# Reordered small jobs in an attention pipeline, and a value matrix folded into the output projection

**Trace summary.** How to read it: one execution, slowest core, us unless ns; L and a number is a source line. 1 busy time by engine, 2 the same in 40 slices (tenths; PEclk the granted TensorE clock), 3 DMA queues, 4 the chain that set the end, 5 groups by cost and what they waited for, 6 DMA issues and landing times.

```text
span 1047.9 us, 25247 instructions
## 1 busy us (share of the span) xinstructions
PE 942.3 (90%) x8128; PEld 694.0 (66%) x8128; DVE 776.8 (74%) x2232; ACT 690.0 (66%) x1680; POOL 569.8 (54%) x1033
## 2 busy tenths in 40 slices
PE   7878999999899989999999998988889899999897
PEld 6755666666666656666666666655456889998575
DVE  3468898998888878988888988976534357964464
ACT  2327777777767767767776776766566577776663
POOL 1535555677757767666766667764356144555000
PEclk9969999999999989999999999998899999999999
DMA  3233333333333223333233333332143133321721
GB/s 90 69 110 85 93 105 101 88 92 108 109 92 94 86 84 105 115 96 92 84 104 101 111 90 87 94 85 87 39 139 97 41 95 100 85 75 54 201 81 41
DMA packets 103753, 97.01 MB, mean 93 GB/s; under 512 B 11205, under 2 KB 95447, under 8 KB 99015
## 3 DMA queue, kind: packets, MB, share of 16 engines
q1 hardware_dynamic: 92535, 82.69, 28.1%
q0 software_dynamic: 4576, 9.42, 2.7%
q10 hardware_dynamic: 6512, 3.29, 1.3%
HBM read 67.78 MB, written 26.71 MB: 90 GB/s over the span
## 4 chain that ended last, share of the span: by engine, by line
PE 60%; DVE 15%; DMA 8%; issue 5%; ACT 5%; SPq 3%; POOL 3%; ACTq 1%; DVEq 0%; POOLq 0%
PE bank L678 10%; PE bank L656 7%; DVE arena L1272 6%; PE bank L645 6%; PE bank L813 5%; PE bank L888 5%; PE bank L802 5%; PE bank L633 5%; PE bank L878 4%; DMA big<-split_qk 2%; PE bank L739 2%; DMA arena<-sorted_tokens 2%; PE bank L694 2%; DMA big<-max_parts 2%; PE bank L726 1%
## 5 line engine op out<-in xcount | busy, mean ns | idle before, releaser
L1272 DVE TENSOR_REDUCE arena<-bank 128x2 f32<-128x512 f32 x512 | 349.0, 684 | 101.5 <-PE bank L656 97.5
L957 ACT ACTIVATE arena<-bank 128x512 f32<-128x512 f32 x512 | 303.2, 602 | 147.0 <-PE bank L645 146.7
L656 PE MATMUL bank<-big 72*128 72x256 bf16 x1024 | 203.4, 282 | 19.2 <-DMA big<-split_qk 11.1
L645 PE MATMUL bank<-big 75*128 75x256 bf16 x1024 | 198.8, 276 | 3.2 <-issue 1.6
L656 PEld LDWEIGHTS bank<-big 72*128 72x128 bf16 x1024 | 87.0, 101 | 98.5 <-issue 33.5
L678 PE MATMUL bank<-arena 128*32 128x256 f32 x2048 | 141.5, 395 | 0.5 <-ACT arena L957 0.5
L1702 POOL DMA_INDIRECT moe_out<-arena x71 | 70.4, 991 | 86.3 <-DVE arena L1450 84.4
L645 PEld LDWEIGHTS bank<-big 75*128 75x128 bf16 x1024 | 98.8, 98 | 23.6 <-issue 6.1
L1087 ACT ACTIVATE arena<-bank,arena 128x128 f32<-128x128 f32 x284 | 81.0, 369 | 33.8 <-PE bank L878 33.8
L678 PEld LDWEIGHTS bank<-arena 128*32 128x32 f32 x2048 | 54.8, 112 | 50.0 <-issue 26.0
L633 PE MATMUL bank<-ident,arena 128*128 128x128 f32 x448 | 79.4, 284 | 5.5 <-DVE arena L1358 1.3
(11 more groups left out here) (198 smaller groups left out, 1847.7 us busy)
## 6 DMA issues: line engine op xcount, KB each, us to landing
big<-split_qk SPq DMA_DIRECT2D x192, 192.0 KB
split_qk<-arena SPq DMA_DIRECT2D x64, 192.0 KB, 2.3
arena<-sorted_tokens SPq DMA_DIRECT2D x71, 64.5 KB, 1.9
res<-in_x SPq DMA_DIRECT2D x32, 128.0 KB, 4.3
arena<-mod_rows SPq DMA_DIRECT2D x64, 64.0 KB, 2.9
arena<-mod_rows SPq DMA_DIRECT2D x32, 128.0 KB, 3.1
big<-in_w SPq DMA_DIRECT2D x16, 256.0 KB, 5.1
big<-moe_out SPq DMA_DIRECT2D x8, 512.0 KB, 7.0
```

The source lines that it names most:

```text
L645: last = pe.matmul(exp_bank[h % 2][:, k * S:(k + 1) * S], k_all[0:ALL_ROWS, buf, h, k * P:(k + 1) * P], q_all[0:ALL_ROWS, buf, h, :], star ...
L656: last = pe.matmul(max_bank[h % 2][:, q * S:(q + 1) * S], q_all[0:QK_ROWS, buf, h, q * P:(q + 1) * P], k_all[0:QK_ROWS, buf, h, :], start= ...
L957: act.activation(probs[:, probs_slot(t, slot), :], exp_bank[slot % 2][:], ACT.Exp, scale=ATT_SCALE).then_inc(exp_done, 1)
L1272: dve.tensor_reduce(neg_max[:, slot // HALF, :, slot % HALF], max_bank[slot % 2][:].rearrange("p (q k) -> p q k", q=TPB), AX.X, ALU.max, n ...
```

**Timings so far.**

| what | value |
|---|---|
| time, median of 3 | 1057.96 us |
| the profiled execution: its time, its span | 1049.66 us, 1047.9 us |
| busy over the span: TensorE, VectorE, ScalarE, GpSimd | 90%, 74%, 66%, 54% |
| from 300 to 500 us (pipeline): TensorE busy | 183.26 of 200 us |
| the same: VectorE, ScalarE, GpSimd | 172.01, 143.23, 136.99 us |
| the same: granted TensorE clock, DMA share | 0.97, 0.34 |
| shares of the chain that ended last: TensorE, VectorE, DMA | 60%, 15%, 8% |

**Computes.**

```python
mod = (silu(c) @ wmod).reshape(32, 6, 1, 128)
sa, ca, ga, sb, cb, gb = mod[:, 0], ...        # ga, gb: kept away from zero
h = layernorm(x) * (1 + ca) + sa
# linear attention
q = softmax(h @ Wq, axis=-1)
k = softmax(h @ Wk, axis=-2)
v = h @ Wv
ctx = einsum('bnd,bne->bde', k, v) / sqrt(8)
y = einsum('bnd,bde->bne', q, ctx) / 128
x = x + ga * (y @ Wo + bo)
h = layernorm(x) * (1 + cb) + sb
x = x + gb * ffn(h)      # softmax attention of 16 heads of 8, then experts
```

**Patch.** Order: the transposes of the softmax attention's context (`ctx_T`) and their copy go ahead of the FRONT work in slot 7, the product of the small context with the output matrix (`lin_m`) goes from slot 12 to slot 11, and GpSimd's counts for the routing from slot 7 to slot 10. Folding: the product of value and output matrix is made once, and the context product takes the normalised rows instead of the values; the scale (1 + ca) is put on when the context is copied, and the part of the shift sa is a bias row by batch, which is written to memory with the other modulations and loaded with ga. The value rows and their copy fall away. In the set-up ScalarE's first exponential goes ahead of its DMA issues, the modulations are stored by SyncE, and the shared weights are issued at the end of turn 1.

```diff
-    ("qv", FRONT, 4), ("k", FRONT, 5), ("qk_T", FRONT, 7), ("ctx_T", BACK, 7), ("att_out", BACK, 8),
-    ("lin_ctx", FRONT, 10), ("max_T_lo", MAX, 10), ("lin_m", FRONT, 12), ("h_T", NORM, 12), ("moe_in_T", BACK, 13),
+    ("q", FRONT, 4), ("k", FRONT, 5), ("ctx_T", BACK, 7), ("qk_T", FRONT, 7), ("att_out", BACK, 8),
+    ("lin_ctx", FRONT, 10), ("max_T_lo", MAX, 10), ("lin_m", FRONT, 11), ("h_T", NORM, 12), ("moe_in_T", BACK, 13),
...
-PRE = {"top": 2, "key": 3, "rank_key": 4, "best": 5, "onehot": 6, "count": 7}
+PRE = {"top": 2, "key": 3, "rank_key": 4, "best": 5, "onehot": 6, "count": 10}
...
# SyncE, first turn of FRONT
+                        sp.wait_ge(mods_ready, 3)
+                        for n, row in zip((0, 2, 3, 4), (2, 4, 3, 5)):
+                            sp.dma_start(mod_dram[:, n, :], mods[:, row, :]).then_inc(mods_stored, 16)
                         sp.wait_ge(mods_stored, 64)
+                        sp.wait_ge(fold_step, 3)
+                        sp.dma_start(mod_dram[:, 1, :], bias_rows).then_inc(bias_stored, 16)
+                        sp.wait_ge(bias_stored, 16)
...
-                    sp.dma_start(mod_ga[:], mod_rows(b, 0, 1)).then_inc(ga_loaded, 16)
+                    sp.dma_start(mod_ga[:], mod_rows(b, 0, 2)).then_inc(ga_loaded, 16)
# TensorE
+            pe.transpose(bank[4][:, 0:D], w_v, ident[:]).then_inc(fold_full, 1)
...
+                if b == 0 and slot == SLOT["q"] + 2:
+                    pe.wait_ge(fold_step, 1)
+                    pe.matmul(bank[5][:, 0:D], w_vT, w_lo[:], start=True, stop=True).then_inc(fold_full, 1)
+                if b == 0 and slot == SLOT["q"] + 4:
+                    pe.wait_ge(fold_step, 2)
+                    pe.matmul(bank[4][0:B, 0:D], modT[:, 0, :], w_vo[:], start=True, stop=True).then_inc(fold_full, 1)
...
-                        last = pe.matmul(w[:, 2 * D * n:2 * D * (n + 1)], hT[:, n * P:(n + 1) * P], w_qv[:],
+                        last = pe.matmul(w[:, D * n:D * (n + 1)], hT[:, n * P:(n + 1) * P], w_q[:],
...
-                        last = pe.matmul(w[:, 0:D], v_lin[:, n, :], qk_T[:, 1, n * P:(n + 1) * P],
+                        last = pe.matmul(w[:, 0:D], xn[:, n, :], qk_T[:, 1, n * P:(n + 1) * P],
...
-                    close_bank("lin_m", pe.matmul(w[:, 0:D], ctx_lin[:], w_lo[:], start=True, stop=True))
+                    close_bank("lin_m", pe.matmul(w[:, 0:D], ctx_lin[:], w_vo[:], start=True, stop=True))
...
-                if slot == SLOT["ctx_T"]:
-                    taken(pe, t, "ctx_rows0")
-                    taken(pe, t, "ctx_rows1")
-                    transpose_tiles(t, "ctx_T", [o_rows[:, n, :] for n in range(TPB)])
...
+                    if active(t, BACK) and slot == SLOT["ctx_T"]:
+                        taken(pe, t, "ctx_rows0")
+                        taken(pe, t, "ctx_rows1")
+                        transpose_tiles(t, "ctx_T", [o_rows[:, n, :] for n in range(TPB)])
                     if active(t, FRONT):
                         front(t, slot)
# ScalarE (the copy of ctx_T goes ahead of front() in the same way)
-                    free(act.activation(v_lin[:], w[:, :, 1, :], ACT.Copy), "qv")
...
-                    free(act.activation(ctx_lin[:], bank_of("lin_ctx")[:, 0:D], ACT.Copy), "lin_ctx")
+                    free(act.activation(ctx_lin[:], bank_of("lin_ctx")[:, 0:D], ACT.Copy,
+                                        scale=modT[:, 1, bass.ds(b, 1)]), "lin_ctx")
# VectorE
                         if active(t, FRONT):
-                            full(dve, t, "x_T")
+                            full(dve, t, "lin_ctx")
                         normalise(xn, lambda n: tile(res, t, n), mv_a, rs_a, t, rstd_a, norm_a)
...
                     full(dve, t, "lin_out")
+                    dve.wait_ge(ga_loaded, 16 * b + 16)
...
-                                                        q_rec[:, n:n + 1], b_lo[:], ALU.mult, ALU.add)
+                                                        q_rec[:, n:n + 1], mod_ga[:, 1, :], ALU.mult, ALU.add)
```

More of the change, by code:

```diff
@@ L168, in sem @@
             return ctx.enter_context(nc.semaphore(name))
-        mod_dram = nc.dram_tensor("mod_rows", [B, 4, D], F32, kind="Internal").ap()
+        mod_dram = nc.dram_tensor("mod_rows", [B, 5, D], F32, kind="Internal").ap()
         split_dram = nc.dram_tensor("split_qk", [2, PARTS, P, S], BF16, kind="Internal").ap()
@@ L193, in adaln_block @@
         fin = big[:, 0:B * S].rearrange("p (t d) -> p t d", d=D)
-        w_qv = sb("w_qv", [P, 2 * D])
+        w_q = sb("w_q", [P, D])
         w_k = sb("w_k", [P, D])
         w_lo = sb("w_lo", [P, D])
+        w_vo = sb("w_vo", [P, D])
         w_qkv = sb("w_qkv", [P, 3 * D])
@@ L251, in adaln_block @@
         q_exp = take([TPB, D])
-        v_lin = take([TPB, D])
         k_neg = take([1])
@@ L277, in adaln_block @@
         rows_in = x3[0:NVEC, 0, :]
-        mod_ga = take([1, D])
+        mod_ga = take([2, D])
         mod_b = take([2, D])
@@ L330, in adaln_block @@
          half_ready, silu_step, silu_exp, setup_full, setup_taken, mod_step, slots_cleared, slots_stored,
-         ones_ready, ones_row_ready, ids_ready, upper_ready, order_ready) = sems(
+         ones_ready, ones_row_ready, ids_ready, upper_ready, order_ready,
+         fold_full, fold_step, bias_stored) = sems(
              "c_loaded rows_loaded front_loaded weights_loaded shared_loaded mods_ready mods_stored ident_ready consts_ready "
              "half_ready silu_step silu_exp setup_full setup_taken mod_step slots_cleared slots_stored ones_ready "
-             "ones_row_ready ids_ready upper_ready order_ready")
+             "ones_row_ready ids_ready upper_ready order_ready fold_full fold_step bias_stored")
         (x_loaded, ga_loaded, modb_loaded, gb_loaded, max_full, max_done, exp_full, exp_done, pv_done, q_max_ready,
@@ L460, in adaln_block @@
         c_T = h_norm[:, 1, 0:B]
+        w_v, w_vT = o_T[:, 0:D], o_rows[:, 0, :]
+        bias_rows = o_rows[0:B, 1, :]
         wmod = keep_flat[:, 0:6 * D]
@@ L465, in adaln_block @@
         FIRST_WEIGHTS = [
-            (w_qv[:, 0:D], wqkv_lin_d[0]), (w_qv[:, D:2 * D], wqkv_lin_d[2]), (w_k[:], wqkv_lin_d[1]),
+            (w_q[:], wqkv_lin_d[0]), (w_k[:], wqkv_lin_d[1]), (w_v[:], wqkv_lin_d[2]), (w_lo[:], wo_lin_d),
         ]
         WEIGHTS = [
-            (w_lo[:], wo_lin_d), (w_qkv[:], wqkv_d), (w_ao[:], wo_d), (w_log[:], wlog_d),
+            (w_qkv[:], wqkv_d), (w_ao[:], wo_d), (w_log[:], wlog_d),
             (b_lo[:], bo_lin_d.unsqueeze(0).to_broadcast([P, D])),
@@ L516, in iteration @@
                     b = t - FRONT
-                    if isinstance(b, int) and b == 0:
+                    if b == 0:
+                        sp.wait_ge(mods_ready, 3)
+                        for n, row in zip((0, 2, 3, 4), (2, 4, 3, 5)):
+                            sp.dma_start(mod_dram[:, n, :], mods[:, row, :]).then_inc(mods_stored, 16)
                         sp.wait_ge(mods_stored, 64)
+                        sp.wait_ge(fold_step, 3)
+                        sp.dma_start(mod_dram[:, 1, :], bias_rows).then_inc(bias_stored, 16)
+                        sp.wait_ge(bias_stored, 16)
                     wait_apart(sp, y_scaled, b)
                     wait_apart(sp, ga_loaded, 16 * b)
-                    sp.dma_start(mod_ga[:], mod_rows(b, 0, 1)).then_inc(ga_loaded, 16)
+                    sp.dma_start(mod_ga[:], mod_rows(b, 0, 2)).then_inc(ga_loaded, 16)
                 if active(t, NORM):
@@ L525, in iteration @@
                     wait_apart(sp, modb_loaded, 16 * b)
-                    sp.dma_start(mod_b[:], mod_rows(b, 1, 2)).then_inc(modb_loaded, 16)
+                    sp.dma_start(mod_b[:], mod_rows(b, 2, 2)).then_inc(modb_loaded, 16)
                 if active(t, BACK):
@@ L530, in iteration @@
                     wait_apart(sp, gb_loaded, 16 * b)
-                    sp.dma_start(mod_gb[:], mod_rows(b, 3, 1)).then_inc(gb_loaded, 16)
+                    sp.dma_start(mod_gb[:], mod_rows(b, 4, 1)).then_inc(gb_loaded, 16)
                 if active(t, EXP):
@@ L689, in front @@
                     transpose_tiles(t, "x_T", [xn[:, n, :] for n in range(TPB)])
-                if slot == SLOT["qv"]:
-                    w = open_bank(t, "qv")
+                if b == 0 and slot == SLOT["q"] + 2:
[4 more added lines that the diff above has]
+                    pe.matmul(bank[4][0:B, 0:D], modT[:, 0, :], w_vo[:], start=True, stop=True).then_inc(fold_full, 1)
+                if slot == SLOT["q"]:
+                    w = open_bank(t, "q")
                     taken(pe, t, "x_T")
                     for n in range(TPB):
-                        last = pe.matmul(w[:, 2 * D * n:2 * D * (n + 1)], hT[:, n * P:(n + 1) * P], w_qv[:],
+                        last = pe.matmul(w[:, D * n:D * (n + 1)], hT[:, n * P:(n + 1) * P], w_q[:],
                                          start=True, stop=True)
-                    close_bank("qv", last)
```

(40 more changed lines are left out.)

**Outcome.** The edit saved 0.86% of the run time.

The kernel after takes 1048.05 us (median of 20 runs, 1039.74 to 1059.66); the kernel before, run beside it, 1055.14 us (1050.29 to 1063.78). The ratio is 0.9914, with a 95% interval of 0.9892 to 0.9936: about 9 us faster, where 32 us were forecast.

What follows compares the result with a forecast made beforehand. The prediction took TensorE and VectorE in lockstep over two banks of scores to bound the kernel. 29 us from shorter turns plus 3 us from the counts, set-up zero, gave 1058 - 32 = 1026 us, range 1010 to 1046 us.

Steps and rivals of the forecast that it cites:

- What bounds the turn: Pipeline from 80 to 740 us: TensorE, the busier, and VectorE run in lockstep over two banks of scores, 21.67 us a turn.
- What TensorE saves in a turn: TensorE in each pipeline turn: half-width query/value products save 0.42 us and three stalls shrink or go, 1.82 us at most.
- the waits of 0.27 and 0.39 us: TensorE stalls before lines 705 and 765, forecast to shrink because context transposes going first give ScalarE time for its copies.
- The 0.74 us in slot 13: TensorE stall behind line 1314, forecast to go with the small matrix product one slot earlier.
- Half of it lands: Over 32 pipeline turns, half the TensorE saving arrives because VectorE's work is unchanged: 0.9 us a turn, 29 us.
- The counts: 3 us: Later GpSimd counts let the split of the maxima go first; of some 10 us of stalls, 3 us are gained.
- Set-up: zero: Before the first output: ScalarE loses 1.58 us of DMA issue, but a bias row goes through memory; counted as zero.
- The way to the other side: Ten routing turns: counts three slots later stall the rank product by 4.1 us each, 41 us; kernel ends near 1067 us.

**Why the prediction was wrong.**

The main cause of the measured outcome: the change's 9 us (ratio 0.9914) come from GpSimd's counts, which three slots later no longer hold up the split of the row maxima, for which TensorE had waited 1.40 us in each of five routing turns. Its larger part, the folded matrix and the earlier small products, brought no measurable time, because a second loop with almost the same length as the turn then held the pipeline, the one through SyncE's queue of transfers (the SyncE loop). The counts alone, put into the kernel before, gave 1041.4 us against 1054.65 us; the whole change without the counts gave a ratio of 1.0032 (0.9975 to 1.0089). And when SyncE merely issued the store of the split queries and keys ahead of three small transfers, the changed kernel fell from 1048.05 to 1003.86 us.

- **What bounds the turn.** The prediction took the turn of 21.67 us as set by TensorE and VectorE in lockstep over two banks of scores. For the kernel before, the runs agree that SyncE does not set it: with four small transfers left out in each turn, its 27 full turns fell by 3 us only. The step that failed is that nothing else would hold the turn once these engines had less to do. From slot 0 a turn also runs through the copy of the high row maxima 5.6 us later and then 16 us of SyncE: three issues, a store that must land (2.39 us), six issues, three issues, and 5.29 us until the last has landed; in the kernel after, one turn of that is 21.41 us. The prediction had no line of SyncE in it, though the kernel before showed SyncE idle for only 0.78 us ahead of its last three issues.
- **What TensorE saves in a turn, 1.82 us at most.** The pieces were read rightly where they were: the query product went from 1.03 to 0.61 us, and the waits of 0.27 and 0.39 us went. The 0.74 us in slot 13 stayed as 0.68 us, since the norm of the same slots was next to release it.
- **Half of it lands, 0.9 us in 32 turns: 29 us.** Here the sum broke. The 27 turns of the full pipeline fell from 597.36 to 591.08 us, 0.23 us a turn, the shorter routing turns included. With the SyncE loop shortened in both kernels, by leaving out four of its small transfers in each turn, the median turn was 21.61 us without the change and 20.47 us with it, 1.1 us less, and the two lay 35.6 us apart (1037.84 and 1002.22 us), the counts included. So the sizes of the engines' work were about right, the half itself being a guess that came out near (1.1 us for 0.9), and the condition that nothing else holds the turn was wrong.
- **The counts: 3 us.** Too small by a factor of four to five: 13 us alone, 1.2% within the change. The prediction summed the waits for the split of the maxima (3.2 us in a window of 200 us) and discounted them; it left out that a routing turn's granted clock was 0.93 and not 1.00, so that the turn lost 2.7 us for a wait of 1.40 us. In the traces, four routing turns that became shorter account for 8 us; where the rest of the 13 us arises stays open.
- **Set-up: zero.** The fifth output came at 91.69 in place of 93.49 us; right within 2 us, which is less than executions with the same set-up differ by: two variants of the changed kernel gave 92.78 and 96.36 us. The pipeline's end was worse: from the last output to the shared expert the kernel after needs 90.0 us, the kernel before 83.5 us, with clocks of 0.85 and 0.90 from 700 to 740 us.
- **The way to the other side** (counts too late for the rank product, 41 us) did not come about: the later counts alone made the kernel before faster by 13 us.

The changed kernel waits more than the old one did: from 80 to 690 us its score products wait 20.0 us for transfers in place of 2.5 us. TensorE, which arrived earlier at a point that a transfer opens, gained nothing by it, and lost a little on top: after pauses of 1.04 and 0.79 us, 16 products took 1.77 us in place of 1.07, and the granted clock over the whole span fell from 0.971 to 0.958. That is consistent with the counts alone (0.9864) being no worse than the whole change (0.9914), but the intervals overlap, and whether the fold and the small products cost a few microseconds in this setting stays open. Of the 44 us that the store's place gives, the traces put 34 us into the 27 full turns, whose median fell from 21.40 to 20.35 us and of which one in place of eight is above 22.5 us.

The Trainium skill, page "Perfetto Trace Analysis", section "What 'DMA-bound' means", names the issuing engine's sequencer as one of the things that a kernel can be bound on. The trace agrees for about half of a turn: in the kernel after SyncE issues from 409.39 to 420.49 us with no pause over 0.1 us but the 1.92 us for the store. The Trainium skill, page "DMA: Bandwidth & Descriptors", section "Issuing engines are not separate DMA queues", calls the time to initiate a DMA usually small relative to the DMA itself. A single issue is small here too: 0.65 us, where the transfer has landed 5.29 us after its issue began. But an issue takes 0.62 to 0.69 us for 4 KB of maxima as for 192 KB of spreads, and the twelve of them in a turn (7.7 us) are over a third of the loop, so in this kernel they cannot be neglected.

**What to carry to other kernels.**

Before counting on a shorter turn in a software pipeline, follow every loop that closes over a turn, the one through the DMA-issuing engine too, from slot 0 to the next slot 0, and compare their lengths: a gain on the longest ends at the second longest. On the issuing engine, put whatever must land in memory first and fill the time until it has landed with issues that nobody waits for yet; here that was worth 44 us in the changed kernel. Price a stall of TensorE by the length of the whole turn with and without it, not by the stall alone, since the clock can fall behind it, as it did in most turns with such a stall here.

**What the runs showed of the hardware.**

The issue of a transfer on SyncE cost 0.62 to 0.66 us for 4 KB of row maxima and 0.64 to 0.69 us for a spread of 192 KB, while a store of 192 KB took 0.44 us and loads of 64 to 128 KB mostly 0.33 to 0.44 us: between these transfers the size did not set the cost of the issue. Pauses of TensorE of 0.8 to 1.4 us, in a stream that is otherwise 90% busy, were mostly followed by a lower granted clock: 0.74 over the 6 us around the pauses of 1.04 and 0.79 us at 316 us, and 0.93 over that turn; after 1.16 us at 403 us it stayed at 1.00.
